# Threes instead of fours: re-pacing GpSimd's scatters and gathers beside the experts of a routed feed-forward layer

## The chip, the cores and the metric

One core of a Trainium2 chip runs the whole program in one launch. The metric is the device time of that launch in microseconds; the median of several timed runs counts. One further execution was recorded by the hardware profiler; its rows are read below.

## The reference, cut to what matters

There are 128 graphs of 64 nodes with 128 features, 8192 rows in all, which the kernel treats as 64 tiles of 128 rows.

```
x = x + gnn(layernorm(x), adj)        # layer norm, adj @ h, two 128x128 products, relu
z = layernorm(x)
scores = z @ Wg.T + bg                # 8 experts
top2, probs = softmax over the two best scores
for e in range(8):
    y = relu(z @ W1[e].T + b1[e]) @ W2[e].T + b2[e]     # 128 -> 512 -> 128
    out += combine[..., e] * y
x = x + out
```

Only the two chosen experts of each row need to be computed. The kernel sorts rows by expert, computes each expert on its own rows, and adds the two results back.

## The kernel before

The 64 tiles are cut into five groups of 8, 16, 16, 16 and 8 tiles (`GS`). Each group passes through these steps: the graph layer in quads of four tiles, the routing on VectorE, which ends in a list of row places (`IDX`), a **scatter** that writes each row twice, to its experts' places in a DRAM buffer `rows`, the experts, and a **gather** that fetches each row's two results from `yrows`.

Scatter and gather are indirect DMAs that GpSimd (Pool) issues, one for 128 rows, two for each tile. A group of 16 tiles has 32 of them, a group of 8 has 16. Pool issues them in this order: scatter 0, scatter 1, gather 0, scatter 2, scatter 3, gather 1, scatter 4, gather 2, gather 3, gather 4.

The experts run over 84 blocks of up to 256 rows (`NP`); the groups' first blocks are 0, 12, 32, 52 and 72 (`P0`). For a block p, TensorE (PE) makes the hidden layer in two halves (`hidden`, lines 1036 to 1038), ScalarE (ACT) takes each half through relu (`high_half`, line 844), VectorE (DVE) makes the low part of its split (`low_half`, line 611), PE makes the output (`output`, lines 1052 to 1065), and ACT copies it to SBUF (`y_copy`, line 852), which raises the semaphore `y_made` by one. PE's order is hidden(p), then output(p-1), with the graph layer's work for later quads put between by hand (`START`, `FINISH`), and routing of later groups (`ROUTE`). So output(p) is issued behind hidden(p+1).

The sync engine (SP) issues the loads of scattered rows with a transposing DMA (`load_rows`, line 249), one for a chunk of two blocks, the stores of the experts' results (`store_y`, line 258), the adjacency loads and the stores of the result, all in one queue. The first four chunks of a group are placed four to one blocks ahead of the group's first block; the first of them waits for the group's whole scatter:

```
if ch == C0[g]:
    sp.wait_ge(scattered[g], 2 * GS[g] * 16)
```

`hidden` of a chunk's first block waits for that load. A gather starts when all stores of its group have landed. The graph work, the routing and the combining adds (`COMBINE`, line 630, placed by block) run beside the experts of earlier groups. What the change touches is how Pool's issues are spread over blocks: `PACE_S` and `PACE_G` give a count of finished blocks for a scatter's or gather's first transfers, and `pace` makes Pool wait for `y_made`. Scatter 0 and gather 4 have no pace.

Of the kernel before, what the change touches and what calls it, by code (L numbers as in the profile page):

```python
# [64 lines left out]
STATS = {2: 1, 3: 9, 4: 29}  # L65
ROUTE = {2: 17, 3: 30, 4: 44}

PACE_S = {1: -1, 2: 18, 3: 31, 4: 47}
PACE_G = {0: 12, 1: 39, 2: 52, 3: 72}
COMBINE = {0: 31, 1: 33, 2: 54, 3: 56, 4: 59, 5: 61, 6: 75, 7: 77, 8: 79, 9: 81}  # L70


def turns(n, j, ring):

    return len(range(j, n, ring))
# [6 lines left out]
def build(nc, x, adj, wgn, w1, w2, b1, b2, kf, kh, out):  # L82
    ctx = ExitStack()
    with ctx:
# [6 lines left out]
        def sem(name):  # L91
            return ctx.enter_context(nc.semaphore(name))
# [96 lines left out]
        y_done, y_made = sem("y_done"), sem("y_made")  # L189
# [136 lines left out]
        @block.gpsimd  # L326
        def _(pool):
            nc.gpsimd.memset(ADJ[:, :], 0.0).then_inc(adj_zero, 1)
            nc.gpsimd.memset(ZERO, 0.0).then_inc(zero_made, 1)
            nc.gpsimd.memset(B2[:, :], 0.0).then_inc(b2_zero, 1)  # L330

            def pace(first, four):

                if first + four > 0:
                    pool.wait_ge(y_made, first + four)

            def scatter(g):
                pool.wait_ge(slots_made, g + 1)
                pool.wait_ge(xlo_made, Q0[g + 1])
                pool.wait_ge(xhi_made, Q0[g + 1])  # L340
                pool.wait_ge(zero_out[g % 2], 16)
                if g >= 2:

                    for j in range(XR):
                        pool.wait_ge(xb_in[j], 16 * turns(C0[g - 1], j, XR))
                for t in range(GS[g]):
                    if g in PACE_S and t % 2 == 0:
                        pace(PACE_S[g], t // 2)
                    for k in range(2):
                        col = 2 * T0[g] + k * GS[g] + t  # L350
                        src = (g % 2 * TM + t) * 2 * P
                        nc.gpsimd.indirect_dma_start(  # L352
                            rows[g % 2], bass.IndirectOffsetOnAxis(ap=IDX[:, col:col + 1], axis=0),
                            XHL[:, src:src + 2 * P].bitcast(F32), None).then_inc(scattered[g], 16)

            def gather(g):
                for j in range(YR):
                    pool.wait_ge(y_out[j], 16 * turns(C0[g + 1], j, YR))
                if g >= 2:
                    pool.wait_ge(combined, Q0[g - 1])  # L360
                for t in range(GS[g]):
                    if g in PACE_G and t % 2 == 0:
                        pace(PACE_G[g], t // 2)
                    for k in range(2):
                        col = 2 * T0[g] + k * GS[g] + t
                        dst = (t * 2 + k) * P
                        nc.gpsimd.indirect_dma_start(  # L367
                            YG[g % 2][:, dst:dst + P], None, yrows[g],
                            bass.IndirectOffsetOnAxis(ap=IDX[:, col:col + 1], axis=0)).then_inc(gathered[Q0[g] + t // GT], 16)

            scatter(0)
            scatter(1)
            gather(0)
            scatter(2)
            scatter(3)
            gather(1)
            scatter(4)
            gather(2)
            gather(3)
            gather(4)  # L380
            for n in range(NQ):
                pool.wait_ge(gathered[n], 2 * GT * 16)
# [822 lines left out]
```

## Time and profile before

| | |
|---|---|
| median of 3 runs | 630.49 us (629.59 to 633.44) |
| the profiled execution's own time | 636.05 us |
| its span, first to last instruction | 634.2 us |
| TensorE matmul busy | 416.8 us, 66% of the span |
| VectorE, ScalarE, GpSimd busy | 47%, 38%, 39% |
| mean granted TensorE clock | 0.812 |

The span is 1.85 us shorter than the execution's own time. In the rows, times are in us from the span's start; the second number of a timeline row is the duration; the brackets give the idle time ahead of it on its engine and what ended it. "remote" means that the profile shows no instruction whose end released the waiter. Copies of the output (line 852) count blocks: copy number k stands for `y_made` reaching k.

### The profile page before, as it was taken

The page shows a single profiled execution, that of the slowest core. Times are in us where ns is not written, and L with a number is a line of the kernel's source. Part 1 is how long each engine was busy: PE and PEld are TensorE (multiplying, and loading weights), DVE is VectorE, ACT ScalarE, POOL GpSimd, SP SyncE. Part 2 cuts the span into 40 slices and gives each one's busy share as a digit, 9 for nine tenths or more (in the row PEclk, how much of TensorE's full clock was granted, in tenths as well). Part 3 has the DMA queues.
Part 4 walks back from the last instruction along what each step waited for, and adds up shares of the span by engine and source line. Part 5 has one row for each costly group of instructions (what it writes and reads, how often), then busy time and mean ns, then how long its engine had stood idle before and what let it go on. Part 6 is the DMA issues. An engine that isn't in the chain of part 4 may idle for free.

```text
span 634.2 us, 12162 instructions
## 1 busy us (share of the span) xinstructions
PE 416.8 (66%) x3927; PEld 348.4 (55%) x3927; DVE 297.6 (47%) x1023; ACT 239.2 (38%) x519; POOL 248.4 (39%) x263
## 2 busy tenths in 40 slices
PE   3896462579868852987835677567675998477700
PEld 3773452469758841866724566456553887455500
DVE  6787692156642950357912152442332643143731
ACT  3867430256746613644412434122212443122200
POOL 2007117550260065510274565644565100755072
PEclk9978596599977995899876887977878899787955
DMA  8933821124332221242212332432242542322341
GB/s 297 363 126 95 237 47 58 52 65 94 77 79 51 57 63 58 63 91 58 63 55 83 88 84 74 87 85 67 65 106 71 119 118 68 80 67 59 101 143 39
DMA packets 86539, 59.47 MB, mean 94 GB/s; under 512 B 57426, under 2 KB 78546, under 8 KB 85844
## 3 DMA queue, kind: packets, MB, share of 16 engines
q1 hardware_dynamic: 78292, 41.92, 24.4%
q0 software_dynamic: 8192, 16.79, 9.7%
q8 instruction: 38, 0.62, 0.4%
q14 instruction: 17, 0.14, 0.1%
HBM read 19.61 MB, written 28.38 MB: 76 GB/s over the span
## 4 chain that ended last, share of the span: by engine, by line
PE 35%; another core or an unknown queue 20%; issue 18%; DVE 14%; ACT 8%; POOL 2%; DMA 1%; ACTq 0%; DVEq 0%; SPq 0%; POOLq 0%
PE PH L1036 5%; PE PY L1060 4%; PE PY L1065 4%; PE PH L1038 4%; PE PH L1037 4%; PE PY L1061 4%; ACT HH L844 2%; POOL YG L367 2%; DVE HL L611 2%; PE PY L1052 2%; PE PB L953 2%; ACT N L787 2%; PE PC L977 1%; ACT X L780 1%
## 5 line engine op out<-in xcount | busy, mean ns | idle before, releaser
L352 POOL DMA_INDIRECT rows<-XHL,IDX x128 | 123.0, 961 | 208.8 <-DVE IDX L583 145.2
L611 DVE SCALAR_TENSOR_TENSOR HL<-PH,HH 128x512 f16<-128x512 f32 (+1 forms) x168 | 108.1, 672 | 189.6 <-ACT HH L844 130.6
L367 POOL DMA_INDIRECT YG<-yrows,IDX x128 | 121.1, 946 | 165.2 <-DMA yrows<-YB 94.8
L844 ACT ACTIVATE HH<-PH 128x512 f16<-128x512 f32 (+1 forms) x168 | 94.6, 583 | 129.4 <-remote 86.4
L1061 PE MATMUL PY<-W2H,HL 128*128 x652 | 126.4, 237 | 10.7 <-issue 10.6
L1060 PE MATMUL PY<-W2H,HH 128*128 x652 | 126.4, 237 | 7.6 <-issue 7.4
L1036 PE MATMUL PH<-XT,W1H 128*128 128x256 f16 (+1 forms) x396 | 111.2, 283 | 18.0 <-issue 16.3
L1065 PE MATMUL PY<-W2L,HH 128*128 x652 | 109.6, 236 | 13.7 <-issue 13.7
L1037 PE MATMUL PH<-XT,W1H 128*128 128x256 f16 (+1 forms) x396 | 110.4, 281 | 11.2 <-issue 11.2
L1038 PE MATMUL PH<-XT,W1L 128*128 128x256 f16 (+1 forms) x396 | 110.2, 281 | 10.0 <-issue 10.0
L852 ACT ACTIVATE YB<-PY 128x256 f32<-128x256 f32 x84 | 31.9, 379 | 188.5 <-remote 135.2
L1061 PEld LDWEIGHTS PY<-W2H,HL 128*128 128x128 f16 x652 | 69.9, 107 | 14.2 <-issue 13.5
L1060 PEld LDWEIGHTS PY<-W2H,HH 128*128 128x128 f16 x652 | 69.5, 107 | 9.7 <-issue 7.2
L1052 PE MATMUL PY<-B,KH 128*128 x99 | 27.9, 282 | 65.4 <-ACT YB L852 30.6
L1065 PEld LDWEIGHTS PY<-W2L,HH 128*128 128x128 f16 x652 | 59.0, 107 | 15.8 <-issue 15.2
L1036 PEld LDWEIGHTS PH<-XT,W1H 128*128 x396 | 43.2, 109 | 36.4 <-issue 26.9
L1038 PEld LDWEIGHTS PH<-XT,W1L 128*128 x396 | 42.8, 108 | 18.7 <-issue 12.7
L1037 PEld LDWEIGHTS PH<-XT,W1H 128*128 x396 | 42.8, 108 | 18.3 <-issue 13.8
L1052 PEld LDWEIGHTS PY<-B,KH 128*128 128x128 f16 x99 | 10.1, 102 | 77.7 <-issue 76.6
L630 DVE SCALAR_TENSOR_TENSOR X<-YG,PR,X 128x128 f32<-128x128 f32 x128 | 36.2, 347 | 17.2 <-DMA YG<-yrows,IDX 16.6
L462 DVE SCALAR_TENSOR_TENSOR X<-PA,X 128x512 f32<-128x512 f32 x12 | 8.3, 690 | 66.2 <-remote 41.1
L780 ACT ACTIVATE X<-X,SHI,SC 128x128 f32<-128x128 f32 x64 | 26.4, 486 | 0.0
(192 smaller groups left out, 517.6 us busy)
## 6 DMA issues: line engine op xcount, KB each, us to landing
yrows<-YB SPq DMA_DIRECT2D x37, 256.0 KB
rows<-XT SPq DMA_DIRECT2D x2, 2496.0 KB, 12.5
YG<-in_w SPq DMA_DIRECT2D x2, 2048.0 KB, 11.8
out<-X SPq DMA_DIRECT2D x16, 256.0 KB
X<-in_x SPq DMA_DIRECT2D x3, 1024.0 KB, 5.3
ADJ<-in_adj SPq DMA_DIRECT2D x32, 64.0 KB
rows<-XHL,IDX POOLq DMA_INDIRECT x128
YG<-yrows,IDX POOLq DMA_INDIRECT x128
```

Of the source, the lines that this page charges most:

```text
L352: nc.gpsimd.indirect_dma_start(rows[g % 2], bass.IndirectOffsetOnAxis(ap=IDX[:, col:col + 1], axis=0), XHL[:, src:src + 2 * P].bitcast(F32 ...
L367: nc.gpsimd.indirect_dma_start(YG[g % 2][:, dst:dst + P], None, yrows[g], bass.IndirectOffsetOnAxis(ap=IDX[:, col:col + 1], axis=0)).then_ ...
L611: nc.vector.scalar_tensor_tensor(layer(HL[:, at:at + 2 * BW], p), layer(PH[p % 2 * 2 + h][:, :], p), 0.0, layer(HH[:, at:at + 2 * BW], p), ...
L630: ins = nc.vector.scalar_tensor_tensor(tile(X, t), y, PR[:, pr:pr + 1], tile(X, t), ALU.mult, ALU.add)
L844: nc.scalar.activation(layer(HH[:, at:at + 2 * BW], p), layer(PH[p % 2 * 2 + h][:, :], p), ACT.Relu).then_inc((hia_made, hib_made)[h], 1)
L1036: nc.tensor.matmul(o, wh, hi, start=True, stop=False)
L1037: nc.tensor.matmul(o, wh, lo, start=False, stop=False)
L1038: last = nc.tensor.matmul(o, wl, hi, start=False, stop=True)
L1052: nc.tensor.matmul(PY[:, k * n * P:(k + 1) * n * P], KH[:, H_B2M:H_B2M + P], b2, start=True, stop=False, skip_group_check=True)
L1060: nc.tensor.matmul(o, HH[:, at:at + P], wh, start=False, stop=False, skip_group_check=True)
L1061: nc.tensor.matmul(o, HL[:, at:at + P], wh, start=False, stop=False, skip_group_check=True)
L1065: last = nc.tensor.matmul(o, HH[:, at:at + P], wl, start=False, stop=c == C - 1, skip_group_check=True)
```

## The change

Pool's transfers had gone out in fours: one wait ahead of every second tile, for `first + t/2` finished blocks. Now there is one wait ahead of every third transfer, for `first + n/3`, where n counts the transfers. The first counts are changed too, as the diff shows. By the new numbers scatter 1 waits for 1 to 11 finished blocks, scatter 2 for 21 to 31, scatter 3 for 34 to 44, scatter 4 for 54 to 59, and the gathers 0 to 3 for 12 to 17, 44 to 54, 59 to 69 and 72 to 82. Before, these were 1 to 6, 18 to 25, 31 to 38, 47 to 50, and 12 to 15, 39 to 46, 52 to 59 and 72 to 79. Nothing else changes: the same 256 transfers, in the same order.

```
-PACE_S = {1: -1, 2: 18, 3: 31, 4: 47}
-PACE_G = {0: 12, 1: 39, 2: 52, 3: 72}
+PACE_S = {1: 1, 2: 21, 3: 34, 4: 54}
+PACE_G = {0: 12, 1: 44, 2: 59, 3: 72}
...
-            def pace(first, four):
-
-                if first + four > 0:
-                    pool.wait_ge(y_made, first + four)
+            def pace(first, n):
+
+                if n % 3 == 0:
+                    pool.wait_ge(y_made, first + n // 3)
...
                 for t in range(GS[g]):
-                    if g in PACE_S and t % 2 == 0:
-                        pace(PACE_S[g], t // 2)
                     for k in range(2):
+                        if g in PACE_S:
+                            pace(PACE_S[g], 2 * t + k)
...
                 for t in range(GS[g]):
-                    if g in PACE_G and t % 2 == 0:
-                        pace(PACE_G[g], t // 2)
                     for k in range(2):
+                        if g in PACE_G:
+                            pace(PACE_G[g], 2 * t + k)
```

## Rows read from the trace of the kernel before

**Rows 1.** Costliest groups: Pool's scatters (L352) and gathers (L367).

```profile
L352 POOL DMA_INDIRECT rows<-XHL,IDX x128 | 123.0, 961 | 208.8 <-DVE IDX L583 145.2
L367 POOL DMA_INDIRECT YG<-yrows,IDX x128 | 121.1, 946 | 165.2 <-DMA yrows<-YB 94.8
```

**Rows 2.** Busy time by stretch: PE, PEld, DVE, ACT, POOL; granted clock, DMA, GB/s.

```profile
92.00:118.00 26.00, 8.03 (x66) 6.56 (x63) 7.66 (x34) 1.58 (x3) 19.10 (x20) 0.64 0.23 66
...
498.00:516.00 18.00, 17.07 (x229) 15.85 (x227) 10.36 (x21) 9.88 (x19) 0.00 (x0) 1.00 0.56 124
```

**Rows 3.** Timeline of ACT, copies 62 and 67, no Pool transfer between.

```profile
501.50 0.39 ACT L852 ACTIVATE YB<-PY 128x256 f32<-128x256 f32 x1 [0.85 <-PE PY L1065]
...
515.29 0.39 ACT L852 ACTIVATE YB<-PY 128x256 f32<-128x256 f32 x1 [0.85 <-PE PY L1065]
```

**Rows 4.** Timeline, all engines, paced fours: an output's last matmuls, copies 57, 58, 60.

```profile
474.42 0.38 PE L1065 MATMUL PY<-W2L,HH 128*128 x2
...
477.21 0.39 ACT L852 ACTIVATE YB<-PY 128x256 f32<-128x256 f32 x1 [4.76 <-remote]
...
477.87 0.94 POOL L367 DMA_INDIRECT YG<-yrows,IDX  x1 [1.68 <-ACT YB L852]
...
482.10 0.39 ACT L852 ACTIVATE YB<-PY 128x256 f32<-128x256 f32 x1 [3.52 <-remote]
...
490.37 0.94 POOL L367 DMA_INDIRECT YG<-yrows,IDX  x1 [2.82 <-ACT YB L852]
...
496.05 0.39 ACT L852 ACTIVATE YB<-PY 128x256 f32<-128x256 f32 x1 [4.74 <-remote]
```

**Rows 5.** Timeline of ACT, copies 23 and 26: paced fours beside graph work.

```profile
254.38 0.39 ACT L852 ACTIVATE YB<-PY 128x256 f32<-128x256 f32 x1 [0.48 <-PE PY L1065]
...
274.12 0.39 ACT L852 ACTIVATE YB<-PY 128x256 f32<-128x256 f32 x1 [3.57 <-remote]
```

**Rows 6.** Timeline of ACT, copies 8 and 12: graph work, no Pool transfer.

```profile
145.64 0.39 ACT L852 ACTIVATE YB<-PY 128x256 f32<-128x256 f32 x1 [0.86 <-PE PY L1065]
...
165.90 0.28 ACT L852 ACTIVATE YB<-PY 128x128 f32<-128x128 f32 x1
```

**Rows 7.** Timeline: copies 2, 11 and 21, and the first transfers of scatters 1, 2.

```profile
91.39 0.39 ACT L852 ACTIVATE YB<-PY 128x256 f32<-128x256 f32 x1 [2.54 <-PE PY L1065]
...
92.67 0.96 POOL L352 DMA_INDIRECT rows<-XHL,IDX  x1 [25.98 <-DVE IDX L583]
...
160.00 0.39 ACT L852 ACTIVATE YB<-PY 128x256 f32<-128x256 f32 x1
...
221.79 0.39 ACT L852 ACTIVATE YB<-PY 128x256 f32<-128x256 f32 x1 [0.32 <-PE PY L1065]
...
223.97 1.00 POOL L352 DMA_INDIRECT rows<-XHL,IDX  x1 [32.14 <-DVE IDX L583]
```

**Rows 8.** Timeline: scatter 1's last transfer, and SP's load that waited for it.

```profile
139.26 0.96 POOL L352 DMA_INDIRECT rows<-XHL,IDX  x1 [0.30 <-issue]
...
141.50 1.24 SPq L249 DMA_TRANSPOSE XT<-rows  x1
```

**Rows 9.** The chain that ended last: the last store of results, to its landing.

```profile
600.23 2.09 DMA yrows<-YB
```

**Rows 10.** PE's waits, total, times, longest: the rank product behind the routing's mask.

```profile
PE PC L983 <- DVE MK L531: 3.8, 2, 3.0
```

**Rows 11.** Timeline of ACT: copies 31, 34, 69, 73 and 84.

```profile
294.42 0.39 ACT L852 ACTIVATE YB<-PY 128x256 f32<-128x256 f32 x1 [1.76 <-PE PY L1065]
...
310.71 0.39 ACT L852 ACTIVATE YB<-PY 128x256 f32<-128x256 f32 x1 [0.37 <-PE PY L1065]
...
524.30 0.39 ACT L852 ACTIVATE YB<-PY 128x256 f32<-128x256 f32 x1 [1.65 <-PE PY L1065]
...
538.87 0.39 ACT L852 ACTIVATE YB<-PY 128x256 f32<-128x256 f32 x1 [0.85 <-PE PY L1065]
...
599.92 0.28 ACT L852 ACTIVATE YB<-PY 128x128 f32<-128x128 f32 x1 [1.42 <-PE PY L1065]
```

## The prediction, written before the change was run

> **What bounds the kernel now.** The table of busy shares comes first: TensorE is the busiest engine, but only at 66%, so something keeps the experts waiting. Pool's 256 indirect transfers take 0.95 us each and hardly vary by kind [rows 1]; with the 0.30 us between two of them [rows 8] they go out every 1.25 us. Then I read the block times, as distances between ACT's copies. With no transfer near and no graph work, five blocks take 13.79 us, 2.76 us each, and ACT's wait is ended by PE's own last matmul [rows 3]. With a four in each block, three blocks take 18.84 us, 6.28 us each [rows 4]. With a four and graph work: 19.74 us for three, 6.6 each [rows 5]. With graph work alone: 20.26 us for four, 5.1 each [rows 6].
>
> How a four costs that is seen in one block [rows 4]. PE's last output matmuls end at 474.80 by the record, yet ACT's copy starts at 477.21, and the profile calls what ended its wait "remote". Of a four that begins at 490.37, the last transfer ends 3 x 1.25 + 0.94 us later, at 495.06; the copy follows at 496.05, 1.0 us after it. So **while Pool emits transfers, PE's finished work isn't handed on**, and it is released about 1 us after Pool pauses. The copy then triggers the next four 0.66 us later (477.21 to 477.87). A four's block is this loop: 0.66 + 4.69 + 1.0 = 6.35 us, against the measured 6.28. PE, ACT and DVE fit inside it.
>
> Where Pool doesn't pause, it is worse. Scatters 1, 2 and 3 each begin late, when routing has made the places (DVE's IDX is the releaser [rows 7]), and by then several counts are already reached. So 20 transfers go out in one run. In such a run PE is busy for 8.03 of 26 us, at a mean granted clock of 0.64; in the stretch without transfers it is 17.07 of 18 us, at 1.00, which is 2.4 GHz [rows 2]. Around scatter 2's run two blocks take 32.6 us, from 221.79 [rows 7] to 254.38 [rows 5]. Beside the experts the bound is thus the loop through Pool; the 34 us after the last copy [rows 11] belong to gather 4, which isn't touched.
>
> **The change part by part.** It adds waits on Pool's queue and removes no instruction. More waits cost Pool nothing on the path: behind a waiting transfer stand only later transfers.
>
> *The price of a three.* The trace has none. By the loop: 0.66 + 2 x 1.25 + 0.94 + 1.0 = 5.1 us; by subtraction: 6.28 - 1.25 = 5.03 us. I take 5.1. The bounds: some blocks in fours are released early, as 482.10 is, 4.2 us after the first transfer's start at 477.87 [rows 4], which makes 4.2 the low end; the high end is a four's own 6.28. With graph work a four gave 6.6, less 1.25 makes 5.35, but blocks with graph work alone take 5.1 on average and PE and ACT hand work over more than once in them, so I take 5.5.
>
> *The path by stretches, from copy to copy.*
> - Copies 2 to 11 (scatter 1): 68.6 us before [rows 7]. After, the counts 1 and 2 are already reached at 92.67, so six go at once: 1.3 us of start, 6 x 1.25 and a tail of some 1.6 give 10.4 for the first block; then four bare blocks at 5.1 and four with graph work at 5.5. Sum 52.8, gain 15.8.
> - Copies 12 to 21 (gather 0): 55.9 us before [rows 6, 7]. After, six blocks at 5.5 and three at 5.1: 48.3, gain 7.6.
> - Copies 21 to 31 (scatter 2): 72.6 us before [rows 7, 11]. After, the first three go at 223.97, 2.2 us after copy 21 instead of 0.66, so 7.0 for that block, and nine at a mean of 5.4: 55.6, gain 17.0.
> - Copies 34 to 69 (scatter 3, gather 1, scatter 4, gather 2): 213.6 us before [rows 11]. After, a closed chain of 35 blocks, each with a three: 12 with graph work at 5.5, 23 at 5.1. Where one series ends and the next begins, at 44, 54 and 59, five, five and four go together: 5 x 1.25 more. Sum 189.6, gain 24.0. The eight blocks that had run at 2.76 us without transfers [rows 3] are given up in this sum.
> - Copies 73 to 84 (gather 3): 61.1 us before [rows 11]. After, a six (10.4), nine threes at 5.1 and a short last block of some 2: 58.3, gain 2.8.
>
> Gains together: 67.2 us.
>
> *What the late ends cost.* The last two transfers of scatter 1 now wait for copy 11, and its group begins with block 12; those of scatter 2 wait for copy 31, and its group begins with block 32. Both loads stand in SP's queue four blocks early, waiting for the whole scatter, and behind them stand stores of results, adjacency loads and the next loads. PE wants hidden(12) right behind copy 11. It gets it after 0.66 for the trigger, 1.25 + 0.96 for two transfers, 1.28 until SP's load starts (140.22 to 141.50 [rows 8]), 1.24 for its issue and its landing. No row shows that landing; the store that ends the chain lands in 2.09 us [rows 9], which I take, with nothing as the low end and twice that as the high one. Together 7.4 us after copy 11 started, where PE would have gone on some 0.6 us after it: a stall of **6.8 us**. At block 32 PE waits 3.0 us for the routing's mask anyway [rows 10], and the mask is made during the stall: 3.8 us. Queued behind SP's waiting load, the stores of blocks 6 and 7 leave some 5 us after copy 11; their buffer is wanted again by copy 13, later than that. The adjacency loads held up there are for quads some blocks away. Of the other series, scatter 4 ends at count 59 for block 72, gather 1 at 54 for adds placed up to block 61, gather 3 at 82, ahead of gather 4: these cover themselves.
>
> The Trainium skill, "DMA: Bandwidth & Descriptors", section "Anatomy of one DMA — SWDGE (gpsimd) path", puts a fixed 2.0 us on a transfer from GpSimd, most of it completion. The trace's 1.28 us at scatter 1's end is less [rows 8]; by the page each late end would cost 0.7 us more, an estimate of 1.4 us in all.
>
> *Clock.* After each stall PE runs at 1.2 GHz for a while, as in the runs of twenty, where the mean granted clock is 0.64 [rows 2]. For two stalls and the sixes I allow 5 us.
>
> The sum: 67.2 - 6.8 - 3.8 - 5 = 51.6 us; I say **51**. From the profiled execution's 636.05 us that makes 585; the median lies 5.6 us under that execution, so the forecast for it is 630.5 - 51 = **580 us**. Some 73 blocks carry a three or more, so each 0.1 us of a three's price is worth 7 us.
>
> **The rivals.**
> - *A price for each transfer, not for each pause.* Then a transfer costs what it takes in fours: (6.28 - 2.76) / 4 = 0.88 us bare, (6.6 - 5.1) / 4 = 0.38 beside graph work. A three's block takes 2.76 + 2.64 = 5.4 us bare, 5.1 + 1.1 = 6.2 with graph work. Some 38 bare blocks and 33 others add 11 + 23 us: a gain of 17 is left, 613 us. For it: the same transfers go out. Against: ACT is released at one distance from Pool's pause, not spread through the four.
> - *Slower: a price for each group, whatever its size.* If the hold lasts as long after three as after four, a block stays at 6.3 us and there are 73 such blocks: 1.0 us x 73 more turns the gain of 51 into a loss of 22, 652 us. It decides from a three's price of about 5.9 us on, where the gain is gone and the late ends at blocks 12 and 32 are left over. For it: the release comes at a pause, and there are more pauses now. Against: 20 transfers in a run hold two blocks for 32.6 us, 1.6 us for each transfer, the same as a four's 6.28 / 4.
> - *A longer tail.* If a group's tail were 2.0 us in place of the 1.0 read, a three would take 6.1 us and 73 blocks 0.85 more each: some 641 us. A four would then take 7.35, and 6.28 was measured. It is the case that the Trainium skill, "DMA: Bandwidth & Descriptors", in the section named, would make with its fixed 2.0 us if the hold ended with a transfer's completion; the trace of the fours speaks against it.
> - *It doesn't do what it says.* If a three doesn't pause before the next count is reached, because its copy comes while Pool still emits, Pool runs on as before and the blocks starve as in the runs of twenty. A three lasts 3.44 us and the early release came at 4.2, so that is little likely; the time would be about that of before, 630 us.
>
> **How the numbers follow.** The forecast has a chance of 0.66, the price by transfer 0.17, the price by group 0.08, the longer tail 0.02, no real change 0.07. About 1% (6 us) is what a measurement of this kernel can tell from no change. The forecast and the price by transfer lie below that by far: faster 0.83; no real change 0.07; slower 0.10. The range holds the forecast with a three between 4.8 and 5.6 us (558 to 617) and the price by transfer; I give **558 to 617**, which leaves the other three rivals out.
>
> **What would show it right or wrong.** In the profile after, no run of Pool transfers beside the experts is longer than six; ACT's copies stand about 5.1 us apart, 5.5 with graph work, from copy 34 to copy 69; a copy starts about 1.0 us after a three's last transfer ends; copy 11 comes about 16 us earlier, and PE then idles some 7 us ahead of block 12, as at block 32 it idles past the mask; the last 34 us stay. The forecast is wrong if the distance of copies stays above 5.9, or if the blocks with graph work can't follow a three at 5.5 because PE and ACT wait for each other several times in one group.

## The result and the profile after

The changed kernel takes **565.86 us** (median of 10 runs, 565.25 to 569.9), against 634.75 us for the kernel before in the same 10 rounds (629.59 to 636.73; its first three runs, 630.49, are the ones in the table above). The ratio is **0.894, with an interval of 0.891 to 0.897**. The forecast was 580, the range 558 to 617: the direction and the path through Pool came, and the time is 14 us below the forecast. Beside the 634.75 us of the same rounds the gain is 68.9 us, where 51 was forecast. The profiled execution took 569.48 us, its span is 567.6, the mean granted clock 0.863 (0.812 before).

First the page's busy line. Pool's two groups of transfers, to be held against [rows 1], have the same counts, 128 each, and last 960 and 944 ns.

```profile
PE 390.9 (69%) x3927; PEld 337.6 (59%) x3927; DVE 297.5 (52%) x1023; ACT 234.8 (41%) x519; POOL 248.1 (44%) x263
```

Pool issues as much as before; only the gaps between its transfers moved. PE is busy for 26 us less (416.8 before) with the same matmuls, which goes with the higher clock. The waits (total, times, longest) show where the starving went. Before:

```profile
ACT YB L852 <- remote: 135.2, 27, 19.4
```

and after:

```profile
ACT YB L852 <- remote: 139.0, 39, 8.2
...
PE PH L1036 <- DMA XT<-rows: 16.8, 2, 9.4
```

The copies wait as long in total as before, but in more and shorter waits; the relus of the hidden layer (line 844), which in the long runs had been starved as well, wait 55 us less ("remote" 86.4 before, 31.1 after). New are PE's two waits for a load, the late ends: 7.4 us ahead of block 12 and 9.4 ahead of block 32, where the stretch as a whole grew by 1.9 us only.

The windows, to be held against [rows 2]: the stretch of scatter 1's start, two slow blocks of scatter 2 (copies 28 to 30), and 18 us from copy 61 on, the blocks that had no transfers before (PE, PEld, DVE, ACT, POOL, granted clock, DMA, GB/s).

```profile
92.00:118.00 26.00, 19.03 (x189) 16.82 (x188) 14.87 (x58) 9.65 (x23) 15.58 (x17) 0.87 0.27 76
...
245.91:259.71 13.80, 11.33 (x100) 10.62 (x99) 5.20 (x14) 7.60 (x17) 5.74 (x6) 0.63 0.12 36
...
427.60:445.60 18.00, 11.58 (x145) 9.98 (x146) 5.15 (x8) 5.46 (x12) 10.63 (x12) 1.00 0.47 93
```

In the first, PE does 189 matmuls where it did 66, at a clock of 0.87 where it was 0.64. In the last it pays: 145 matmuls where it did 229 in the 18 us of [rows 2], because these blocks now carry threes. In the second the clock is low after the change too.

One three, in the timeline of all engines (start, duration, what it is, idle time ahead and what ended it), to be read like [rows 4]:

```profile
422.66 0.39 ACT L852 ACTIVATE YB<-PY 128x256 f32<-128x256 f32 x1 [4.61 <-remote]
...
423.31 0.94 POOL L367 DMA_INDIRECT YG<-yrows,IDX  x1 [1.58 <-ACT YB L852]
...
424.63 0.28 PE L1065 MATMUL PY<-W2L,HH 128*128 x2
...
425.81 0.94 POOL L367 DMA_INDIRECT YG<-yrows,IDX  x1 [0.30 <-issue]
...
427.60 0.39 ACT L852 ACTIVATE YB<-PY 128x256 f32<-128x256 f32 x1 [3.57 <-remote]
428.25 0.94 POOL L367 DMA_INDIRECT YG<-yrows,IDX  x1 [1.50 <-ACT YB L852]
...
467.15 0.39 ACT L852 ACTIVATE YB<-PY 128x256 f32<-128x256 f32 x1 [3.69 <-remote]
```

The output's last matmuls end at 424.91. The copy starts at 427.60, 0.85 us after the third transfer's end (425.81 + 0.94), and triggers the next three 0.65 us later. From 422.66 to 467.15 nine blocks take 44.5 us, 4.94 each.

The late end at block 12, with SP's queue and PE:

```profile
143.96 0.39 ACT L852 ACTIVATE YB<-PY 128x256 f32<-128x256 f32 x1
144.63 0.95 POOL L352 DMA_INDIRECT rows<-XHL,IDX  x1 [2.00 <-ACT YB L852]
145.89 0.96 POOL L352 DMA_INDIRECT rows<-XHL,IDX  x1 [0.30 <-issue]
148.14 1.24 SPq L249 DMA_TRANSPOSE XT<-rows  x1
...
151.50 0.39 PE L1036 MATMUL PH<-XT,W1H 128*128 128x256 f16 x1 [7.40 <-DMA XT<-rows]
...
157.47 0.28 ACT L852 ACTIVATE YB<-PY 128x128 f32<-128x128 f32 x1
```

It is the predicted chain: copy 11, two transfers, SP's load, its landing, hidden(12); PE idles 7.40 us and then begins with matmuls of 0.39 us. The mean granted clock of the 6 us from 151.50 is 0.58, near the lower level of 1.2 GHz:

```profile
151.50:157.50 6.00, 6.00 (x40) 5.29 (x40) 1.38 (x2) 2.40 (x5) 0.00 (x0) 0.58 1.00 165
```

The other copies that bound the stretches (2, 21, 31, 34, 73 and 84), and copies 22 and 74, which end the first blocks of scatter 2 and gather 3, from the timeline of ACT:

```profile
90.91 0.39 ACT L852 ACTIVATE YB<-PY 128x256 f32<-128x256 f32 x1 [2.55 <-PE PY L1065]
...
205.90 0.39 ACT L852 ACTIVATE YB<-PY 128x256 f32<-128x256 f32 x1 [0.27 <-PE PY L1065]
214.37 0.39 ACT L852 ACTIVATE YB<-PY 128x256 f32<-128x256 f32 x1 [5.24 <-PE PY L1065]
...
264.80 0.39 ACT L852 ACTIVATE YB<-PY 128x256 f32<-128x256 f32 x1 [3.17 <-remote]
...
282.98 0.39 ACT L852 ACTIVATE YB<-PY 128x256 f32<-128x256 f32 x1 [0.95 <-PE PY L1065]
...
479.59 0.39 ACT L852 ACTIVATE YB<-PY 128x256 f32<-128x256 f32 x1 [0.85 <-PE PY L1065]
...
488.29 0.39 ACT L852 ACTIVATE YB<-PY 128x256 f32<-128x256 f32 x1 [6.79 <-remote]
...
533.50 0.28 ACT L852 ACTIVATE YB<-PY 128x128 f32<-128x128 f32 x1 [1.84 <-PE PY L1065]
```

Stretch by stretch, from copy to copy, in us (before: from [rows 6, 7, 11]):

| stretch | before | forecast | after | gain |
|---|---|---|---|---|
| start to copy 2 | 91.4 | 91.4 | 90.9 | 0.5 |
| 2 to 11, scatter 1 | 68.6 | 52.8 | 53.1 | 15.6 |
| 11 to 12, late end | 5.9 | 12.7 | 13.5 | -7.6 |
| 12 to 21, gather 0 | 55.9 | 48.3 | 48.4 | 7.5 |
| 21 to 31, scatter 2 | 72.6 | 55.6 | 58.9 | 13.7 |
| 31 to 34, late end | 16.3 | 20.1 | 18.2 | -1.9 |
| 34 to 69 | 213.6 | 189.6 | 184.2 | 29.4 |
| 69 to 73 | 14.6 | 14.6 | 12.4 | 2.1 |
| 73 to 84, gather 3 | 61.1 | 58.3 | 53.9 | 7.1 |
| 84 to the end | 34.3 | 34.3 | 34.1 | 0.2 |

They add up to 66.6 us, the difference of the two spans (634.2 - 567.6). The forecast's 51.6 also held 5 us for the clock, which belong to no stretch. The 15.0 us that came beyond it are these 5, 5.4 in 34 to 69, 4.4 in gather 3, and 0.2 in all the other rows together.

### The profile page after: what moved, and what is told of

The parts are those of the page before. It is cut to its first block, busy times and chain, and to the rows that moved or that the text cites. A ratio compares the mean times of both kernels' runs of the same rounds, so it can differ in the third digit from the quotient of the medians.

```text
span 567.6 us, 12162 instructions
## 1 busy us (share of the span) xinstructions
PE 390.9 (69%) x3927; PEld 337.6 (59%) x3927; DVE 297.5 (52%) x1023; ACT 234.8 (41%) x519; POOL 248.1 (44%) x263
## 3 DMA queue, kind: packets, MB, share of 16 engines
q0 software_dynamic: 8192, 16.79, 10.9%
## 4 chain that ended last, share of the span: by engine, by line
another core or an unknown queue 28%; PE 26%; ACT 15%; DVE 13%; issue 9%; DMA 3%; POOL 3%; ACTq 0%; SPq 0%; DVEq 0%; POOLq 0%
ACT HH L844 6%; PE PY L1065 4%; PE PY L1060 3%; PE PY L1061 3%; ACT N L787 3%; PE PH L1036 3%; PE PH L1038 2%; POOL YG L367 2%; PE PH L1037 2%; PE PB L953 2%; ACT N L769 2%; ACT X L780 2%; DVE HL L611 1%; PE PY L1052 1%
## 5 line engine op out<-in xcount | busy, mean ns | idle before, releaser
L352 POOL DMA_INDIRECT rows<-XHL,IDX x128 | 122.9, 960 | 194.8 <-DVE IDX L583 102.0
L367 POOL DMA_INDIRECT YG<-yrows,IDX x128 | 120.8, 944 | 113.0 <-ACT YB L852 54.2
L1036 PE MATMUL PH<-XT,W1H 128*128 128x256 f16 (+1 forms) x396 | 105.9, 271 | 29.4 <-DMA XT<-rows 16.8
L1061 PE MATMUL PY<-W2H,HL 128*128 x652 | 124.4, 235 | 0.6 <-issue 0.6
L1060 PE MATMUL PY<-W2H,HH 128*128 x652 | 124.2, 234 | 0.0
L844 ACT ACTIVATE HH<-PH 128x512 f16<-128x512 f32 (+1 forms) x168 | 92.8, 585 | 68.1 <-PE PH L1038 34.7
L1065 PE MATMUL PY<-W2L,HH 128*128 x652 | 107.9, 234 | 1.3 <-issue 1.3
L1037 PE MATMUL PH<-XT,W1H 128*128 128x256 f16 (+1 forms) x396 | 104.9, 268 | 3.1 <-issue 2.9
L1038 PE MATMUL PH<-XT,W1L 128*128 128x256 f16 (+1 forms) x396 | 104.4, 267 | 2.7 <-issue 2.7
L1036 PEld LDWEIGHTS PH<-XT,W1H 128*128 x396 | 41.3, 104 | 44.1 <-issue 36.0
L1038 PEld LDWEIGHTS PH<-XT,W1L 128*128 x396 | 40.9, 103 | 8.1 <-issue 3.4
L1037 PEld LDWEIGHTS PH<-XT,W1H 128*128 x396 | 41.1, 104 | 6.8 <-issue 3.6
L787 ACT ACTIVATE N<-X,SHO,SCO 128x127 f32<-128x127 f32 x52 | 21.4, 488 | 5.2 <-DVE SHO L484 5.2
## 6 DMA issues: line engine op xcount, KB each, us to landing
rows<-XT SPq DMA_DIRECT2D x2, 2496.0 KB, 12.7
```

The lines of the kernel that those rows point to most:

```text
L352: nc.gpsimd.indirect_dma_start(rows[g % 2], bass.IndirectOffsetOnAxis(ap=IDX[:, col:col + 1], axis=0), XHL[:, src:src + 2 * P].bitcast(F32 ...
L367: nc.gpsimd.indirect_dma_start(YG[g % 2][:, dst:dst + P], None, yrows[g], bass.IndirectOffsetOnAxis(ap=IDX[:, col:col + 1], axis=0)).then_ ...
L787: ins = nc.scalar.activation(quad(N4, n)[:, k * P:k * P + P - 1], X[:, t * P:t * P + P - 1], ACT.Identity, bias=SHO[:, t:t + 1], scale=SCO ...
L844: nc.scalar.activation(layer(HH[:, at:at + 2 * BW], p), layer(PH[p % 2 * 2 + h][:, :], p), ACT.Relu).then_inc((hia_made, hib_made)[h], 1)
L1036: nc.tensor.matmul(o, wh, hi, start=True, stop=False)
L1037: nc.tensor.matmul(o, wh, lo, start=False, stop=False)
```

## The experiments

The theory is the loop of the prediction: a block with n transfers lasts 0.65 us of trigger, 1.25 for each transfer but the last, 0.94, and a release of about 1 us, unless its own work lasts longer. The rivals are a price for each transfer and a price for each group. Ratios are to the kernel before on the same chip in the same rounds (medians of 638.84 and 639.76 us there).

**Late first counts alone, still in fours.** Scatter 4 and gathers 1 and 2 start two to five counts earlier than in the change, since a series of fours is shorter. Edit of the changed kernel:

```
-PACE_S = {1: 1, 2: 21, 3: 34, 4: 54}
-PACE_G = {0: 12, 1: 44, 2: 59, 3: 72}
+PACE_S = {1: 1, 2: 21, 3: 34, 4: 50}
+PACE_G = {0: 12, 1: 42, 2: 54, 3: 72}
-                if n % 3 == 0:
-                    pool.wait_ge(y_made, first + n // 3)
+                if n % 4 == 0:
+                    pool.wait_ge(y_made, first + n // 4)
```

> Fours as before, but each series starts at the count reached when its routing is done, as in the changed kernel: no run of twenty, a run of eight at most. The loop theory (a block costs 0.65 us of trigger, 1.25 us for each further transfer, and some 0.9 us behind the last) expects 28 blocks between copies 34 and 69 at 6.3 to 6.6 us, the other seven at about 3.1, some 200 us there against 184 with threes and 214 before, and about 32 us less than before in all: a ratio near 0.95, profiled about 604 us. If the runs of twenty were the whole loss, the ratio is that of the change, 0.89. If the size of the groups is everything, it is 1.00.

Measured: 611.36 us, ratio 0.956 (0.950 to 0.962). Its timeline at scatter 1:

```profile
92.17 0.38 ACT L852 ACTIVATE YB<-PY 128x256 f32<-128x256 f32 x1 [2.56 <-PE PY L1065]
93.45 0.96 POOL L352 DMA_INDIRECT rows<-XHL,IDX  x1 [26.41 <-DVE IDX L583]
...
102.30 0.96 POOL L352 DMA_INDIRECT rows<-XHL,IDX  x1 [0.30 <-issue]
105.17 0.38 ACT L852 ACTIVATE YB<-PY 128x256 f32<-128x256 f32 x1 [11.09 <-remote]
```

Eight transfers go in one run where there were sixteen (by the trace of before, the last four of the twenty in [rows 2] go 0.74 us behind the sixteenth; the runs of scatters 2 and 3 are twenty without a pause). That block takes 13.0 us; the copy comes 1.91 us after the last transfer's end. The blocks in fours behind it take 6.4 us, as before the change.

**Threes alone, with the old first counts.** Edit of the changed kernel:

```
+PACE_S = {1: -1, 2: 18, 3: 31, 4: 47}
+PACE_G = {0: 12, 1: 39, 2: 52, 3: 72}
-                if n % 3 == 0:
+                if n % 3 == 0 and first + n // 3 > 0:
```

> Threes, but with the first counts of the kernel before: runs of eleven or twelve where a series starts late or follows another, and no late ends at blocks 12 and 32. The loop theory expects each such run to hold PE for about 16 to 18 us, threes at 4.9 us elsewhere, blocks without transfers at 2.8 to 3.5 between: about 585 us profiled, a ratio near 0.92. If the size of the groups is everything, the time is that of the change or, without the late ends, up to 9 us better (0.88 to 0.89). If the start is everything, 1.00.

Measured: 595.31 us, ratio 0.930 (0.925 to 0.936). Its timeline at scatter 2:

```profile
205.81 0.38 ACT L852 ACTIVATE YB<-PY 128x256 f32<-128x256 f32 x1 [0.30 <-PE PY L1065]
...
207.99 1.00 POOL L352 DMA_INDIRECT rows<-XHL,IDX  x1 [18.26 <-DVE IDX L583]
...
221.96 0.96 POOL L352 DMA_INDIRECT rows<-XHL,IDX  x1 [0.30 <-issue]
225.06 0.38 ACT L852 ACTIVATE YB<-PY 128x256 f32<-128x256 f32 x1 [16.02 <-remote]
```

Counts already passed still let 12 transfers out in one run, and that block takes 19.3 us; in the changed kernel the same block (copies 21 to 22) takes 8.5. The bare threes take 4.9 to 5.05 here too. So each half of the change works alone, the threes with 7.0% and the starts with 4.4%; 0.956 x 0.930 = 0.889, close to the 0.894 of both together.

**The late ends, taken one block earlier.** Scatters 1 and 2 send two more transfers with the first count, so that they end at copies 10 and 30:

```
+                n -= 2 if first in (1, 21) else 0
-                if n % 3 == 0:
-                    pool.wait_ge(y_made, first + n // 3)
+                if n % 3 == 0 or n == -2:
+                    pool.wait_ge(y_made, first + max(n, 0) // 3)
```

> The change, with two more transfers at the head of scatters 1 and 2, so that they end one block earlier with a full three, at counts 10 and 30. The theory of the late ends: the first load then starts about 4.9 us earlier against its use, the stall of 7.5 us ahead of block 12 falls to about 2.5, for 2.5 us more at the head, twice: between 2 and 3 us less than the change around scatter 1, and no gain or a loss of up to 1 us around scatter 2, where PE waits for the routing's mask anyway. In all 1 to 3 us under the change. If the idle time ahead of block 12 has another cause (the stores and loads queued on SP), it stays and the time is 5 us above the change.

Measured: 571.93 us, ratio 0.895 (0.889 to 0.901), no different from the change's. Its timeline at block 12 (line numbers one higher):

```profile
153.67 0.39 PE L1037 MATMUL PH<-XT,W1H 128*128 128x256 f16 x1 [3.79 <-DMA XT<-rows]
```

PE's stall fell from 7.40 to 3.79 us and copies 11 to 12 from 13.5 to 9.7, but copies 2 to 11 grew from 53.1 to 56.9: the two transfers cost at the head what they saved at the end. A gain of 1 to 3 us was expected and didn't come.

**Twos where the series has room.** The counts are written out; scatter 1 begins with a five, gather 0 goes in twos, gather 2 mostly in twos:

```
+def spread(first, sizes):
+    return [w for i, s in enumerate(sizes) for w in [first + i] + [0] * (s - 1)]
+PACE_S = {1: spread(1, [5] + [3] * 9), ...}
+PACE_G = {0: spread(12, [2] * 8), ...,
+          2: spread(59, [2, 2, 2, 2, 3, 2, 2, 3, 2, 2, 3, 2, 2, 3]), ...}
-                if n % 3 == 0:
-                    pool.wait_ge(y_made, first + n // 3)
+                if counts[n]:
+                    pool.wait_ge(y_made, counts[n])
```

> The change, with gather 0 in twos over blocks 12 to 19, gather 2 in ten twos and four threes over 59 to 72, and scatter 1 ending at count 10. By the loop theory a bare block with a two takes 0.65 + 1.25 + 0.94 + 0.9 = 3.7 us, so gather 2's stretch from copy 59 to 73 falls from 63.3 to about 57 us, gather 0's by up to 2, scatter 1's by 2 to 3: about 10 us under the change. By a price for each transfer (0.72 us from a three: 4.93 less 2.76, over 3) a two takes 4.2 us, and the stretch 59 to 73 stays at about 62, since the transfers are as many. By a price for each group, whatever its size, a two takes the 4.9 us of a three and the stretch grows to 69.

Measured: 560.71 us, ratio 0.876 (0.870 to 0.882). Timeline of a two without graph work:

```profile
420.74 0.39 ACT L859 ACTIVATE YB<-PY 128x256 f32<-128x256 f32 x1 [2.22 <-PE PY L1072]
421.39 1.00 POOL L374 DMA_INDIRECT YG<-yrows,IDX  x1 [1.39 <-ACT YB L859]
...
422.69 0.95 POOL L374 DMA_INDIRECT YG<-yrows,IDX  x1 [0.30 <-issue]
424.29 0.38 ACT L859 ACTIVATE YB<-PY 128x256 f32<-128x256 f32 x1 [2.19 <-PE PY L1072]
```

A two's block takes 3.55 us. A three's block takes 4.9, so the price isn't one for each group; a price for each transfer, worked out from that three, (4.9 - 2.76) / 3 = 0.7, would have made it 4.2. The loop stands, with a release of 0.65 us here (422.69 + 0.95 to 424.29); the profile names PE's last matmul as what ended ACT's wait, but by its record that had ended at 422.99. Copies 12 to 21 fell from 48.4 to 43.7 us and 59 to 73 from 63.3 to 58.0.

**Is it Pool's being busy, or its transfers?** Four probes on the kernel before put other work on Pool at copies 61 and on, where the blocks take 2.76 us [rows 3]. The first puts three memsets there:

```
+            for k in range(61, 70):
+                pool.wait_ge(y_made, k)
+                for j in range(3):
+                    nc.gpsimd.memset(SCR[:, :], 0.0).then_inc(scr_made, 1)
+                    pool.wait_ge(scr_made, (k - 61) * 3 + j + 1)
```

> The kernel before, with three memsets on Pool (128x1024 f16, about 0.95 us each) triggered by each of the copies 61 to 69, where Pool has nothing else and bare blocks take 2.76 us. If it is Pool's being busy that holds PE's finished work, these blocks take about 4.9 us as with three transfers, some 15 us more in all. If it is the transfers, they stay at 2.76 to 3.1 us.

Measured: 636.79 us in one run (the kernel before 638.77). Pool is busy without pause, and the copies still stand 2.76 us apart:

```profile
501.69 14.06 POOL L384 MEMSET SCR<- 128x1024 f16 x14
502.94 0.38 ACT L859 ACTIVATE YB<-PY 128x256 f32<-128x256 f32 x1 [0.85 <-PE PY L1072]
505.70 0.38 ACT L859 ACTIVATE YB<-PY 128x256 f32<-128x256 f32 x1 [0.85 <-PE PY L1072]
```

The second and third put three and six plain transfers there, of 128 rows of 512 bytes, from SBUF to a spare DRAM buffer; this is the loop of the six:

```
+                for j in range(6):
+                    nc.gpsimd.dma_start(scr[at:at + P, :], SCR[:, :]).then_inc(scr_out, 16)
```

> The kernel before, with three plain (not indirect) transfers on Pool's queue, 128 rows of 512 bytes each from SBUF to a spare DRAM buffer, triggered by each of the copies 61 to 69. If any transfer that Pool emits holds PE's finished work, the blocks take 0.65 us and Pool's own time for three and 0.9 us, where that is above 2.76. If only the indirect kind does, they stay at 2.76 to 3.1 us.

> The kernel before, with six plain transfers of 128 rows on Pool's queue at each of the copies 61 to 68; three of them took Pool 1.60 us and left the blocks at 2.76. If plain transfers hold PE's finished work as indirect ones do, a block takes 0.65 + 3.2 + 0.9 = 4.75 us; if they don't, 2.76, or 3.2 to 3.9 where Pool falls behind without PE waiting for it.

Measured, one run each: 636.97 us (beside 638.77) and 639.16 us (beside a median of 639.76). In the timeline of the second, three transfers take Pool 1.60 us. In that of the third, Pool issues 47 of them without a pause:

```profile
500.22 24.91 POOL L389 DMA_DIRECT2D scr<-SCR  x47 [0.70 <-issue]
501.46 0.38 ACT L864 ACTIVATE YB<-PY 128x256 f32<-128x256 f32 x1 [0.85 <-PE PY L1077]
504.22 0.38 ACT L864 ACTIVATE YB<-PY 128x256 f32<-128x256 f32 x1 [0.85 <-PE PY L1077]
```

By the profile's page they run on the queue of the indirect ones (q0), with 32 packets each, as those have (9728 packets with the 48 of the third probe, 8192 without). The copies stay 2.76 us apart in both. Neither a busy Pool nor plain transfers hold PE's work back.

**Smaller indirect transfers, and single ones.** At copies 61 to 64 three gathers of 32 rows each, at 65 to 68 one of 128 rows:

```
+            probes = [(k, 32) for k in range(61, 65) for _ in range(3)] + [(k, P) for k in range(65, 69)]
+            for i, (k, r) in enumerate(probes):
+                pool.wait_ge(y_made, k)
+                nc.gpsimd.indirect_dma_start(SCR[0:r, ...], None, yrows[2], ...)
```

> The kernel before, with extra indirect gathers into a spare buffer where bare blocks take 2.76 us: at each of the copies 61 to 64 three of 32 rows, at each of 65 to 68 one of 128 rows. By the loop a single one takes 0.65 + 0.94 + 0.9 = 2.5 us, under the block's own 2.76: the second four blocks stay as they are (2.76, and 4.4 to 4.7 further on). By a price for each transfer they take 0.4 to 0.7 us more each. For three of 32 rows: if the hold goes with the number of indirect transfers, 4.9 us; if it goes with the rows that Pool handles, near 2.76 us; if Pool's own time for one falls and the loop holds, 0.65 + 2 x (its time + 0.30) + its time + 0.9 us.

Measured: 648.76 us in one run, 9.0 above the median of before.

```profile
504.70 0.38 ACT L861 ACTIVATE YB<-PY 128x256 f32<-128x256 f32 x1 [3.05 <-remote]
505.35 0.86 POOL L384 DMA_INDIRECT SCR<-yrows,IDX  x1 [1.94 <-ACT YB L861]
...
509.74 0.38 ACT L861 ACTIVATE YB<-PY 128x256 f32<-128x256 f32 x1 [3.67 <-remote]
...
521.97 0.38 ACT L861 ACTIVATE YB<-PY 128x256 f32<-128x256 f32 x1 [0.92 <-PE PY L1074]
522.62 0.94 POOL L384 DMA_INDIRECT SCR<-yrows,IDX  x1 [1.34 <-ACT YB L861]
524.73 0.38 ACT L861 ACTIVATE YB<-PY 128x256 f32<-128x256 f32 x1 [0.85 <-PE PY L1074]
```

Three transfers of a quarter of the rows make a block of 5.04 us, about as much as three whole ones; the four blocks take 20.18 us in place of the 11.43 of before, which is nearly all of the 9 us. A single whole transfer leaves a block at 2.76 us. The loop would make a single one 0.65 + 0.94 + 0.65 = 2.2 us, shorter than the block's own work, so it hides. The cost goes with the number of indirect transfers in a block, and begins with the second.

**The change and the twos again,** side by side on another chip, the same two kernels as before without an edit:

> The changed kernel once more, beside the next one on the same chip: 0.89 of the kernel before.

> The kernel of e4 once more, beside the change: by the loop's prices about 10 us under the change; e4's trace gave 58.0 us against 63.3 for copies 59 to 73 and 43.7 against 48.4 for 12 to 21, so 8 to 11 us, a ratio of 0.98 to the change.

Measured: the change 575.64 us, ratio 0.898 (0.894 to 0.902); the twos 561.0 us, ratio 0.877 (0.873 to 0.881). The twos take 2.5% less than the change there (561.0 / 575.64 = 0.975), and are the fastest version tried.

## Why the prediction was right, and where it missed

- *The loop through Pool:* right as the path. In bare threes (blocks without graph work) the copy comes behind the third transfer and triggers the next three, and 4.9 us is below the 5.9 from which the slower rival would have held. But the rows don't fit a release some 1 us behind Pool's pause, as the prediction had it. Where the block's own work is done by then, it is, from the first transfer's start to the copy, 2.90 us for two (421.39 to 424.29), 4.29 for three (423.31 to 427.60), 5.68 for four (490.37 to 496.05 [rows 4]), 11.72 for eight (93.45 to 105.17) and 17.07 for twelve (207.99 to 225.06): 1.42 to 1.47 for each transfer (1.37 in two more runs of twelve), while Pool emits one every 1.25 to 1.27. Three of 32 rows, which Pool has done 0.2 us sooner, give 4.39 (505.35 to 509.74). So the copy goes by the count of transfers better than by Pool's pause; that is a fit to these runs, not a cause shown. Two things stand outside it: scatter 1's sixteen before the change (92.67 to 112.65, 1.25 each), and four threes of the changed kernel, behind copies 27, 37, 41 and 45, whose copy came 3.5 us after the first one's start.
- *No run longer than six:* missed once. A copy can come while Pool still emits; the next count is then reached, and Pool runs on. This made runs of six from 375.04 and 407.33, and one of eight from 389.47 (the end of gather 1 and the start of scatter 4), where the copy comes with the fifth transfer still out:

```profile
395.15 0.39 ACT L852 ACTIVATE YB<-PY 128x256 f32<-128x256 f32 x1 [4.97 <-remote]
...
395.81 0.96 POOL L352 DMA_INDIRECT rows<-XHL,IDX  x1 [0.31 <-issue]
```

- *The price of a three, 5.1 us:* too high. It measured 4.94, because the release is 0.85 us after a three and not the 1.0 read off a four. The release isn't a constant: 0.65, 0.85, 1.0 and 1.91 us after two, three, four [rows 4] and eight transfers. This is the first mis-sized term. In the seventeen blocks of bare threes (copies 60 to 69 and 74 to 82) it is worth 2.8 us. The other 4.0 of the 5.4 us in 34 to 69 are not separated: single threes there took from 4.15 us (behind copies 41 and 45) to 6.64 (behind copy 39).
- *The stretches in detail:* scatter 1 and gather 0 came within 0.3 us. Scatter 2 took 3.3 more: its first block 8.5 where 7.0 was forecast, and the blocks that end with copies 29 and 30 took 6.1 and 7.7 where 5.4 was. There three things meet, a three, the graph work of later quads and a granted clock of 0.63 (245.91:259.71), and no run separates them. Gather 3 took 4.4 less. Its six took 8.70 (479.59 to 488.29) and not 10.4, since its first transfer went out with copy 73 and not 1.3 us behind it; its eight threes took 4.92 each; and the ninth block, which the prediction counted as a three, carries only the last two transfers and took 3.59.
- *The late end at block 12:* right in its chain and nearly in size, 7.6 us against 6.8. The load's issue and landing took 3.36 us (148.14 to 151.50) where 1.24 + 2.09 were taken. PE stopped at 144.10, 0.14 us after copy 11 had started, where 0.6 was taken; that makes the stall 7.40. From the last transfer's end (145.89 + 0.96) to SP's load it was 1.29 us, as in [rows 8], and from that transfer's start 2.25. The Trainium skill, "DMA: Bandwidth & Descriptors", section "Anatomy of one DMA — SWDGE (gpsimd) path", puts the fixed 2.0 us on setup and completion together. So it is to be held against the 2.25, which it is near, and not against the 1.28 as the prediction did; the 0.7 us more for each late end fall away. At block 32 the cost was 1.9 us and not 3.8.
- *The clock, 5 us:* the second mis-sized term. It falls after the stall at block 12 (0.58 over 6 us), but that loss already lies in the 7.6. Elsewhere the clock rose, from 0.64 to 0.87 at scatter 1 [rows 2] and from 0.812 to 0.863 over the whole span, with the long starvings gone. It also stood low where no stall had been priced, at 0.63 from copy 28 to copy 30. The allowance had only looked at what the change would lower.
- *The rivals:* the price by transfer (613 us), laid on top of the block's own 2.76 us, falls with the twos and the singles; the price by group (652) falls with twos at 3.55 and threes at 4.94; the longer tail (641) falls with releases of 0.65 and 0.85 us. A release at the landing of the last transfer falls too: by SP's load that is 1.29 us after its end, and the copies came 0.65 and 0.85 us after it. That the change doesn't do what it says came true in the three places named above and nowhere else.
- *From 69 to 73* the kernel gained 2.1 us that no step had forecast. The traces have the reason: while copy 69 is held, PE already makes the hidden layer of block 70, from 465.66 on, 1.49 us ahead of the copy. Before the change it began at 525.04, 0.74 us behind that copy.

## What to carry to other kernels

Where Pool's indirect transfers run beside matmuls, count them per block of TensorE's work and spread them: here one in a block is free, two cost 0.8 us (3.55 - 2.76), three 2.2 (4.94 - 2.76), and a run of twelve some 14 (19.3 against the 5.1 of a block with graph work alone). Look for counters that are already passed when a series starts, since they turn a paced series into one run. Price the end of a series too: a load that waits for the whole of it may hold the next group up, and moving the end forward pays only if the head has room.

## What the runs showed of the hardware

- Only Pool's *indirect* transfers hold TensorE's finished work back. Plain transfers issued by Pool (0.54 us each, 47 without a pause) and memsets don't. The Trainium skill, "DMA: Bandwidth & Descriptors", section "SWDGE vs HWDGE vs iDMA", has the direct and the indirect transfers of GpSimd both made by software there. By these runs that shared path alone isn't what holds TensorE up.
- It isn't their data either: 32 rows cost a block as much as 128 do. A transfer's time on Pool hardly falls with its rows, 0.87 us against 0.94.
- In a long run not only the hand-over waits, as the prediction had it: PE's own issue slows to a drip as well. In the kernel with threes and old starts, in the run of twelve from 207.99, PE works on for 7 us and then starts one matmul at a time, once two, with its own issue as the reason of the idle time:

```profile
215.10 0.27 PE L1036 MATMUL PH<-XT,W1H 128*128 128x256 f16 x1
216.51 0.27 PE L1037 MATMUL PH<-XT,W1H 128*128 128x256 f16 x1 [1.14 <-issue]
217.92 0.27 PE L1038 MATMUL PH<-XT,W1L 128*128 128x256 f16 x1 [1.14 <-issue]
...
219.36 0.27 PE L1037 MATMUL PH<-XT,W1H 128*128 128x256 f16 x1 [1.06 <-issue]
```

They start 1.41 to 1.44 us apart, about the time for each transfer by which the copies come. What in the making of an indirect transfer slows PE's sequence down stays open; no run here separates it.
